# Moving the normalisation of the attention input from VectorE to ScalarE and GpSimd, with VectorE's sums merged and its variances taken later

**Profile.** How to read it: one execution, slowest core, us unless ns; L and a number is a source line. 1 busy time by engine, 2 the same in 40 slices (tenths; PEclk the granted TensorE clock), 3 DMA queues, 4 the chain that set the end, 5 groups by cost and what they waited for, 6 DMA issues and landing times.

```text
span 424.6 us, 13832 instructions
## 1 busy us (share of the span) xinstructions
PE 325.0 (77%) x4010; PEld 262.0 (62%) x4011; DVE 275.6 (65%) x1088; ACT 221.7 (52%) x660; POOL 222.5 (52%) x368
## 2 busy tenths in 40 slices
PE   1688887788788789878650399999999998999400
PEld 0356665555555456556530298999999998999300
DVE  4768978788778878865567234555555454555377
ACT  2378866666666665764410254555555555555231
POOL 2422475676576666556575035555555555555352
PEclk9989999999999996998865589999999999999855
DMA  7934321221121110010011312121212211111197
GB/s 205 300 110 146 102 78 46 70 77 48 69 77 57 59 53 21 20 33 26 27 33 53 74 46 61 56 63 61 62 59 62 62 59 53 62 59 49 29 343 223
DMA packets 40332, 33.91 MB, mean 80 GB/s; under 512 B 5046, under 2 KB 33112, under 8 KB 40288
## 3 DMA queue, kind: packets, MB, share of 16 engines
q1 hardware_dynamic: 35360, 24.65, 19.8%
q0 software_dynamic: 4352, 8.43, 5.7%
q10 hardware_dynamic: 576, 0.26, 0.3%
HBM read 18.02 MB, written 15.83 MB: 80 GB/s over the span
## 4 chain that ended last, share of the span: by engine, by line
PE 38%; issue 18%; POOL 18%; ACT 6%; DVE 5%; DMA 4%; SPq 1%; DVEq 1%; another core or an unknown queue 0%; POOLq 0%; ACTq 0%
PE main_scores L680 16%; PE main_scores L694 15%; POOL expert_rows L430 10%; POOL rstd L457 2%; ACT probs L519 2%; ACT qT L512 2%; PE max_scores L671 2%; POOL x_all L437 2%; DVE x_all L903 2%; DVE x_all L907 2%; POOL rstd L450 1%; PE main_scores L613 1%; POOL values L446 1%; DMA yc<-choice_rows 1%; DMA choice_rows<-y_s,dest 1%
## 5 line engine op out<-in xcount | busy, mean ns | idle before, releaser
L472 POOL DMA_INDIRECT choice_rows<-y_s,dest x72 | 80.4, 1116 | 88.9 <-DVE y_s L884 63.5
L537 ACT ACTIVATE hT<-main_scores,ex_cur 128x128 f32<-128x128 f32 x288 | 82.3, 369 | 78.2 <-PE main_scores L680 66.8
L762 DVE TENSOR_REDUCE negmax<-max_scores 128x8 bf16<-128x1024 f32 x64 | 77.9, 1217 | 30.0 <-PE max_scores L581 26.5
L680 PE MATMUL main_scores<-xtT,ex_cur 128*128 128x128 f32 x576 | 81.9, 286 | 2.4 <-DVE xtT L879 1.5
L519 ACT ACTIVATE probs<-main_scores 128x1024 f32<-128x1024 f32 x64 | 62.0, 1021 | 41.6 <-issue 39.7
L694 PE MATMUL main_scores<-w_sb,hT 128*128 x576 | 81.2, 284 | 0.4 <-ACT hT L537 0.4
L680 PEld LDWEIGHTS main_scores<-xtT,ex_cur 128*128 128x128 f32 x576 | 71.4, 195 | 8.7 <-issue 4.1
L430 POOL DMA_INDIRECT expert_rows<-xrow,slot_i x64 | 64.4, 1007 | 16.8 <-issue 16.1
L694 PEld LDWEIGHTS main_scores<-w_sb,hT 128*128 128x128 f32 x576 | 70.6, 193 | 1.8 <-issue 0.6
L874 DVE COPY ex_cur<-ex_sb 128x644 f32 x72 | 35.8, 497 | 51.3 <-issue 44.8
L457 POOL TENSOR_TENSOR rstd<-ve,neg_half 128x1 f32<-128x1 f32 x32 | 17.8, 556 | 52.9 <-DVE ve L747 52.9
(11 more groups left out here) (132 smaller groups left out, 479.0 us busy)
## 6 DMA issues: line engine op xcount, KB each, us to landing
xt<-expert_rows SPq DMA_DIRECT2D x72, 64.5 KB
choice_rows<-zeros SPq DMA_DIRECT2D x16, 256.0 KB
yc<-choice_rows SPq DMA_DIRECT2D x16, 256.0 KB, 5.7
ex_sb<-in_L_ffn_W_dram SPq DMA_DIRECT2D x4, 512.0 KB, 5.1
w_sb<-in_L_ffn_W_dram SPq DMA_DIRECT2D x4, 512.0 KB, 4.8
out_dram<-x_all SPq DMA_DIRECT2D x8, 256.0 KB, 3.3
x_all<-in_x_dram SPq DMA_DIRECT2D x5, 384.0 KB, 5.7
ctx_all<-in_ctx_dram SPq DMA_DIRECT2D x5, 384.0 KB, 6.0
```

The lines of the kernel that those rows point to most:

```text
L472: nc.gpsimd.indirect_dma_start(y_dram, bass.IndirectOffsetOnAxis(ap=dest[:, v, :], axis=0), y_s[:, v, :], None, bounds_check=last_row, oob ...
L537: last = nc.scalar.activation(hT[:, v % 2, c, :], H_BANK[v % 2][:, c * P:c * P + P], ACT.Gelu, bias=ex_cur[:, v, FF + D + c:FF + D + c + 1])
L680: last = nc.tensor.matmul(H_BANK[v % 2][:, c * P:c * P + P], ex_cur[:, v, c * P:c * P + P], xtT[:, v % 2, :], start=True, stop=True)
L762: V.tensor_reduce(negmax[:, m % 3, 2 * h:2 * h + 2, 0:J], S_ALL[:, :].rearrange("p (g j k) -> p g j k", g=2, j=J), AX.X, ALU.max, negate=T ...
```

**Starting point.**

| | before |
|---|---|
| median of 3 runs, us | 424.01 |
| the profiled execution, own time, us | 426.45 |
| its span, us | 424.6 |
| TensorE matmul busy, us (share) | 325.0 (77%) |
| VectorE busy, us (share), instructions | 275.6 (65%), 1088 |
| ScalarE busy, us (share), instructions | 221.7 (52%), 660 |
| GpSimd busy, us (share), instructions | 222.5 (52%), 368 |
| mean granted TensorE clock, share of full | 0.915 |

**Computes.**

```python
x = x + tanh(g_xattn[0]) * xattn(ctx, ctx, layernorm(x), w_out, b_out)   # 16 heads of 8 features
x = x + tanh(g_ffn[0])   * ffn(layernorm(x), Wg, W1, b1, W2, b2)

def layernorm(x, eps=1e-5):
    m = mean(x, axis=-1); v = var(x, axis=-1)
    return (x - m) / sqrt(v + eps)

def ffn(xt, ...):                      # xt: all 4096 tokens
    logits = xt @ Wg                   # 8 experts
    idx1, idx2 = the two largest
    p1 = cumsum(mask1) - mask1         # a token's place in its first expert's queue
    p2 = cumsum(mask2) - mask2 + sum(mask1)
    # each token's row goes to (expert, place); gelu(x W1 + b1) W2 + b2 there;
    # the two results come back weighted by the gates
```

**Change tried.** ScalarE makes xn as `Identity(rstd * x + shift)`, behind its qT instructions; GpSimd takes shift = -mean * rstd in a further instruction behind the power. VectorE's two sums over counts become one of twice the width, and its two additions of epsilon are written some instructions later: the first behind the second half of the maxima, the second behind the places' selection.

```diff
# GpSimd
                 if n is not None:
                     pool.wait_ge(ln1_var, at(n, 1, 1))
+                    wait(pool, xn_ready, at(n, 1, -1))
                     nc.gpsimd.tensor_tensor(rstd1[:, n % 2:n % 2 + 1], ve1[:, n % 2:n % 2 + 1], neg_half[:, :],
                                             ALU.pow).then_inc(ln1_rstd, 1)
+                    wait_alone(pool, ln1_rstd, at(n, 1, 1))
+                    nc.gpsimd.tensor_scalar(shift1[:, n % 2:n % 2 + 1], mv1[:, n % 2, 0:1], rstd1[:, n % 2:n % 2 + 1], -1.0,
+                                            ALU.mult, ALU.mult).then_inc(ln1_shift, 1)
...
# ScalarE
                         last = nc.scalar.activation(qT[:, a % KQ, j, :], QK_T[:, 0:P], ACT.Copy, scale=head_mask[:, j:j + 1])
                     last.then_inc(qkT_ready, 1)
+                if x is not None:
+                    act.wait_ge(ln1_shift, at(x, 1, 1))
+                    wait(act, qkT_psum, at(x, 1, -1))
+                    nc.scalar.activation(xn[:, x % 2, :], x_all[:, cols(x)], ACT.Identity, bias=shift1[:, x % 2:x % 2 + 1],
+                                         scale=rstd1[:, x % 2:x % 2 + 1]).then_inc(xn_ready, 1)
...
# VectorE
-                if x is not None:
-                    dve.wait_ge(ln1_rstd, at(x, 1, 1))
-                    wait(dve, qkT_psum, at(x, 1, -1))
-                    V.tensor_scalar(xn[:, x % 2, :], x_all[:, cols(x)], mv1[:, x % 2, 0:1],
-                                    rstd1[:, x % 2:x % 2 + 1], ALU.subtract, ALU.mult).then_inc(xn_ready, 1)
...
                     wait_alone(dve, ln1_stats, at(n, 1, 1))
-                    ln_aggr(mv1, st1, ve1, n % 2, ln1_aggr, at(n, 1, 1), ln1_var)
+                    wait(dve, ln1_shift, at(n, 1, -1))
+                    V.bn_aggr(mv1[:, n % 2, :], st1[:, n % 2, :]).then_inc(ln1_aggr, 1)
                 maximum(1)
+                if n is not None:
+                    dve.wait_ge(ln1_aggr, at(n, 1, 1))
+                    V.tensor_scalar(ve1[:, n % 2:n % 2 + 1], mv1[:, n % 2, 1:2], LN_EPS, None, ALU.add).then_inc(ln1_var, 1)
...
                 if k is not None:
                     wait(dve, carry_done, at(k))
-                    V.tensor_tensor(place[:, :, :].rearrange("p k e -> p (k e)"), PLACE, carry[:, 1 - k % 2, :], ALU.add).then_inc(place_done, 1)
-                    V.tensor_tensor(carry[:, k % 2, :], CARRY, carry[:, 1 - k % 2, :], ALU.add).then_inc(carry_done, 1)
+                    V.tensor_tensor(places[:, k % 2, :, :], M0[:, 0:4 * E].rearrange("p (u e) -> p u e", u=2),
+                                    places[:, 1 - k % 2, 1:2, :].to_broadcast([P, 2, 2 * E]), ALU.add).then_inc(carry_done, 1)
                 if c is not None:
                     wait_alone(dve, ln2_stats, at(c, 1, 1))
-                    ln_aggr(mv2, st2, ve2, c % 2, ln2_aggr, at(c, 1, 1), ln2_var)
+                    V.bn_aggr(mv2[:, c % 2, :], st2[:, c % 2, :]).then_inc(ln2_aggr, 1)
                 if r is not None:
                     wait_alone(dve, lg_done, at(r, 1, 1))
                     V.max(top_all[:, r, :], lg[:, r % 2, :]).then_inc(top_max, 1)
                 if k is not None:
-                    dve.wait_ge(place_done, at(k, 1, 1))
-                    V.tensor_tensor(place2[:, :, :], place[:, :, :], chosen[:, k % 2, :, :], ALU.mult).then_inc(picked, 1)
+                    dve.wait_ge(carry_done, at(k, 1, 1))
+                    V.tensor_tensor(place2[:, :, :], places[:, k % 2, 0, :].rearrange("p (i e) -> p i e", i=2),
+                                    chosen[:, k % 2, :, :], ALU.mult).then_inc(picked, 1)
+                if c is not None:
+                    dve.wait_ge(ln2_aggr, at(c, 1, 1))
+                    V.tensor_scalar(ve2[:, c % 2:c % 2 + 1], mv2[:, c % 2, 1:2], LN_EPS, None, ALU.add).then_inc(ln2_var, 1)
+                if k is not None:
                     dve.wait_ge(picked, at(k, 1, 1))
```

More of the change, by code:

```diff
@@ L117, in flamingo_layer @@
         rstd1 = sb("rstd1", [P, 2])
+        shift1 = sb("shift1", [P, 2])
         st2 = sb("st2", [P, 2, 6])
@@ L141, in flamingo_layer @@
         chosen = sb("chosen", [P, 2, 2, E], BF16)
-        carry = sb("carry", [P, 2, 2 * E])
-        place = sb("place", [P, 2, E])
+        places = sb("places", [P, 2, 2, 2 * E])
         place2 = sb("place2", [P, 2, E])
@@ L213, in flamingo_layer @@
         row_done, negmax_clear = sem("row_done"), sem("negmax_clear")
-        ln1_stats, ln1_aggr, ln1_var, ln1_rstd, xn_ready = sem("ln1_stats"), sem("ln1_aggr"), sem("ln1_var"), sem("ln1_rstd"), sem("xn_ready")
+        ln1_stats, ln1_aggr, ln1_var, ln1_rstd, ln1_shift, xn_ready = sem("ln1_stats"), sem("ln1_aggr"), sem("ln1_var"), sem("ln1_rstd"), sem("ln1_shift"), sem("xn_ready")
         xb_done = sem("xb_done")
@@ L225, in flamingo_layer @@
         cum_ready, slot_done = sem("cum_ready"), sem("slot_done")
-        place_done, carry_done, picked, ids_done = sem("place_done"), sem("carry_done"), sem("picked"), sem("ids_done")
+        carry_done, picked, ids_done = sem("carry_done"), sem("picked"), sem("ids_done")
         row_out = [sem(f"row_out{u}") for u in range(NX)]
@@ L418, in constants @@
                 nc.gpsimd.memset(every[:, 1, :], -1.0)
-                for t in (carry[:, 1, :], carry0[:, :]):
+                for t in (places[:, 1, 1, :], carry0[:, :]):
                     nc.gpsimd.iota(t.rearrange("p (k e) -> p k e", k=2), [[-1, 2], [REGION, E]], base=MID, channel_multiplier=0,
@@ L741, in scale_weights @@
                 V.tensor_copy(ex_sb[:, :, FF + D:ED], E_BANK[1][:, 0:E * NF].rearrange("p (e c) -> p e c", e=E)).then_inc(prep_done, 1)
[L743 to L747, removed]
             def step(t, n, x, a, m, b, p, q, c, w, r, k, d):
@@ L834, in _ @@
             dve.wait_ge(carry_done, B)
-            last_carry = carry[0:1, (B - 1) % 2, :]
+            last_carry = places[0:1, (B - 1) % 2, 1, :]
             V.tensor_tensor(placed[:, 0:E], last_carry[:, 0:E], carry0[0:1, 0:E], ALU.subtract)
```

**Outcome.** The edit cost 0.85% of the run time.

| | before | changed |
|---|---|---|
| median, us, 17 executions each | 425.89 | 429.44 |
| ratio, with its 95% interval | 1 | 1.0085 [1.0061, 1.0110] |
| the profiled execution, own time, us | 426.45 | 428.33 |
| its span, us | 424.6 | 426.4 |
| first, second, tenth, thirtieth, last exponentials start at, us | 21.42, 25.92, 69.05, 195.00, 206.13 | 22.43, 28.04, 70.55, 198.08, 209.23 |

The kernel is slower by 0.85%, about 3.6 us, and lies above the range of the prediction. The pipeline's part of the profiled execution became 3.1 us longer: 1.0 us by the first exponentials, 0.5 us more by the tenth, 1.6 us more by the thirtieth. The second half, which the change does not touch, was 1.3 us shorter in this execution (the granted clock from 210 to 250 us was 0.66, against 0.58 before), so the spans differ by only 1.8 us.

What follows compares the result with a forecast made beforehand. The prediction took a ring of ScalarE and TensorE to pace the steps. Steady state 0 and start +0.7 us on 424.0 us gave 424.7 us, range 422.3 to 426.8.

Steps and rivals of the forecast that it cites:

- The ring: Steady step of 6.26 us: paced by ScalarE and TensorE, with VectorE outside, idle 1.00 us ahead of its second maximum.
- GpSimd's spare time: Steady steps: 1.7 us of waiting a step takes the added instruction (0.2 to 0.5 us) and first power about 1.3 us later.
- Steady state: 0: Steady steps: the changes on VectorE, ScalarE and GpSimd all fall into or lengthen idle time, 0 us in sum.
- the xn activation: ScalarE behind qT in steady steps: one 128x128 activation of about 0.3 us, taken by 1.57 us of idle time.
- VectorE's two savings: Steady steps: xn instruction (about 0.25 us) and one small sum (0.08 us) leave VectorE, counted as no gain.
- The start: First sequence: normalisation and two transposes now precede the kT copy, near 1.0 us, most lasting to the end, +0.7 us.

Runs made afterwards that it cites:

- both repairs: Changed kernel with the two additions of epsilon at their old places and the tanh behind xn of sequence 0: 426.09 us, ratio 0.9997.
- only the variances: Kernel before with only the two additions of epsilon moved to their later places: 429.83 us, ratio 1.0088.

**Why the prediction was wrong.**

**The main cause.** The change made the kernel 0.85% slower because VectorE now adds epsilon to the two variances later, and this lengthens the ring that sets a step. With only these two additions moved in the kernel before, the ratio was 1.0088 [1.0055, 1.0121]; with them back in the changed kernel it was 1.0011 [0.9989, 1.0033]. The second maximum starts a step's ring; VectorE reaches the second variance, GpSimd raises it to the power and then issues two scatters, and in the steady steps neither the exponentials nor the next second maximum start until 0.5 to 0.7 us after these are over. The first addition now stands ahead of the reciprocal and pushes all behind it back by 0.06 us; the second stands behind MAX8 and the selection of places and comes another 0.05 to 0.06 us later (the two were moved together; their shares are read from the trace). The way from second maximum to first scatter grew from 3.30 to 3.41 us, once per step, and the median step from 6.28 to 6.39 us; over some 22 steps that is 2.4 of the 3.6 us. The scatters do not use the power that stands ahead of them; only GpSimd's order puts them behind it. The places that they do need were ready at 103.55 us, 0.26 us before the power ended (103.81).

**The ring.** The prediction said that a ring of ScalarE and TensorE paces the step (exponentials, oS, transposes, mT, main scores) and that VectorE is not in it, since it idles 1.00 us ahead of its second maximum. This is the step that failed. All members of that ring were there, but it had slack inside: with the scatters still absent, at 38 to 40 us, the exponentials came 1.44 us after TensorE took up the main scores (38.42 to 39.86 us), and with them 2.97 us after (103.88 to 106.85). And where TensorE had half its clock, from 162 to 168 us, its main scores started 1.48 us later in the step, but the step became only 0.12 us longer. The idle time of 1.00 us ahead of the second maximum ended 0.64 us after the second scatter, and with the scatters placed 0.75 us later the step became 0.66 us longer. The scatters in turn stood behind a power that VectorE releases. Idle time on an engine shows only that it waits; it is outside the ring only if nothing it did earlier released what it waits for.

**GpSimd's spare time.** The prediction booked the new shift and the later powers against 1.7 us of GpSimd's waiting per step. That waiting was for the second variance and sat directly ahead of the scatters. One copy of 0.19 us added behind it, in the kernel before, made the way from second maximum to first scatter 0.11 us longer, and the kernel took 431.32 us against 427.65. The page before already had a sign of it, in the chain that ended last:

```profile
PE 38%; issue 18%; POOL 18%; ACT 6%; DVE 5%; DMA 4%; SPq 1%; DVEq 1%; another core or an unknown queue 0%; POOLq 0%; ACTq 0%
PE main_scores L680 16%; PE main_scores L694 15%; POOL expert_rows L430 10%; POOL rstd L457 2%; ACT probs L519 2%; ACT qT L512 2%; PE max_scores L671 2%; POOL x_all L437 2%; DVE x_all L903 2%; DVE x_all L907 2%; POOL rstd L450 1%; PE main_scores L613 1%; POOL values L446 1%; DMA yc<-choice_rows 1%; DMA choice_rows<-y_s,dest 1%
```

The scatters of L430 have 10% of the chain, 42 us, and the exponentials 2%. An engine said to have 1.7 us a step to spare would hardly be that large a part of it. It is a sign and no measure: in the changed kernel the scatters have 4% and the exponentials 5%, though the scatters pace the steps there as well.

**"Steady state: 0".** That it is zero for the xn activation was right: it took 0.52 to 0.55 us behind qT, where the prediction had about 0.3 us, still inside ScalarE's idle time, and with the variances back and the tanh moved the kernel took 426.09 us against 426.16 before, ratio 0.9997 [0.9971, 1.0024]. With it, VectorE's two savings brought nothing, as forecast. The term left out was the place of the two additions, 0.09 to 0.11 us in the median step.

**The start.** Forecast: kT 1.0 us later and 0.7 us of it lasting to the end. kT came 1.08 us later and the first exponentials 1.01 us later. With the tanh behind the first xn they came early again, at 21.14 us, and the ratio went from 1.0085 to 1.0056, overlapping intervals. With the late start left in and only the variances back, 0.5 us of loss remained, -0.5 to 1.4 us by the interval. So 0.7 us fits, but its size is not settled. In the profiles the second step lost a further 1.1 us (4.50 to 5.60), which is no part of this: its main scores' matmuls took 1.06 to 1.21 us each instead of 0.66 to 0.71, TensorE at its lower clock, and that is so in five of eight profiles, with an early start as with a late one.

**Tables.** By the Trainium skill, "ScalarE: Activation LUTs", the section "Table sets: the hidden batching unit", cheap functions such as identity and copy are in every set, so Identity between Exp and Copy should load nothing. The trace agrees: the changed kernel's ScalarE has two table loads of 1.28 us each, one at the start and one ahead of Gelu, as before.

**What stays open.** The runs show that the second maximum comes a fixed time after the scatters, and that delaying the scatters delays the steps; they do not show how. Neither instruction waits for a scatter by a semaphore; both wait for TensorE. The semaphore updates in the trace show that it is TensorE's signals that come late, and neither ScalarE nor VectorE: the four signals of the main scores are at 39.76 to 39.86 us without scatters, 1.33 to 1.44 us after TensorE took them up, but at 106.75 to 106.85 us with them, 2.86 to 2.97 us after, and the first of the four comes 0.41 to 0.47 us after the second scatter's end in the steps from 59 to 161 us. The matmul records, whose ends are modelled, end at 105.25 us. Whether the work or only its signal is held back is not shown. By the Trainium skill, "SBUF — State Buffer", the section "SBUF: two separate sides", TensorE and ScalarE have ports of their own and only VectorE and GpSimd share a pair, which would leave TensorE undisturbed; no run here tells what does hold its results back. A kernel without scatters was not run. Also not located is about 1.3 us of the 3.7 us between the medians that the moved additions alone made (four executions; the lower end of the interval is 2.3 us).

**What to carry to other kernels.**

Before idle time is spent, follow what ends it back to its origin: if the engine that waits is the one whose next work releases the others, its waiting is a link of the ring, and what is added behind it lengthens every step. Here an instruction that holds up the next one by 0.06 us, written ahead of one that feeds another engine, cost these 0.06 us in every step; look for the small instruction that releases a long chain elsewhere (here a 128x1 addition ahead of a power and two scatters) and write it as early as its operands allow. Where a line that looks harmless has a tenth of the chain that ended last, explain that share first, but do not take a small share as proof of the contrary. And before two profiles are compared, look at the granted clock and at how long equal matmuls take in both.

**What the runs showed of the hardware.**

- While GpSimd issued the two indirect scatters (1.05 and 0.96 us, 0.30 us apart), TensorE's signals came late, and with them what depends on them: from the start of the main scores to the exponentials 2.97 us, against 1.44 us without scatters, at a granted clock of 1.00 in both stretches. With the scatters 0.75 us later, the exponentials mostly came out of their lockstep and the second maximum stayed in it, 0.52 to 0.56 us behind the second scatter in most steps.
- At a granted clock of 0.50 from 162 to 168 us TensorE started the main scores 1.48 us later than usual, and the step became 0.12 us longer. At the start of the kernel the same matmuls took 1.06 to 1.21 us in five profiles and 0.59 to 0.71 us in three, and the second step 5.60 us in the five and 4.2 to 4.5 us in the three, whatever the kernel's start was.
- The distance from the second scatter's start to the exponentials was 1.55 to 1.56 us in the median of three runs on one chip, and 1.49 us in the two on another (both repairs, and only the variances); the changed kernel has 1.48 and the kernel before 1.51 us. Kernels with late variances are on both sides, so the variances do not explain it.
- ScalarE's activation with bias and scale per partition took 0.48 to 0.55 us for 128x128 from SBUF, against 0.25 to 0.30 us for a copy of the same size from PSUM and 0.36 us on average for VectorE's version.
